# Variance of y from squares on ScalarE for the two last tiles, and a newly searched order, in a fused attention and feed-forward block

## The chip, the cores and the metric

The kernel runs on all 8 cores of one Trainium2 chip. Each core takes 4 of the 32 sequences and holds a copy of the weights; the cores exchange nothing. The metric is the device time of the slowest core, in microseconds (us), as the median of several runs. In the profile PE is TensorE's matmul, PEld its weight load, DVE is VectorE, ACT is ScalarE, POOL is GpSimd and SP is SyncE.

## The reference

For each sequence of 256 tokens with 128 features:

```python
def _layernorm(x):                       # over the last axis, eps = 1e-5
    return (x - mean(x)) / sqrt(var(x) + eps)

def _L0_attn_ref(x, Wqkv, Wo):           # 8 heads of 64
    q, k, v = split(x @ Wqkv.T)          # per head
    q, k = q + pe, k + pe                # sinusoidal table
    probs = softmax(causal(q @ k.T / sqrt(64)))
    return concat(probs @ v) @ Wo.T

def _L0_ffn_ref(x, weight, aux_weight1, aux_weight2, bias):
    return tanh(x @ weight @ aux_weight1 @ aux_weight2 + bias)

x = x + _layernorm(_L0_attn_ref(_layernorm(x), Wqkv, Wo))
x = x + _layernorm(_L0_ffn_ref(_layernorm(x), ...))
```

Everything is float32.

## The kernel before

A sequence is a "batch" b = 0..3, with two tiles of 128 tokens (t = 0, 1). Four pairs of heads for each of four batches give 16 "units" u = 0..15. Every engine has one queue of steps, written out by hand as a list of calls in program order; an engine takes its next step only when the one ahead of it has been issued and its semaphores have come. So the order of the calls is the schedule. Tables at the head of the file say which engine does a step that several could do (`SCALED_BY`, `TURNED_BY`, `HEADS_BY` and so on) and which of the eight PSUM banks a product goes to (`QK_BANK` and so on). A bank is free again when its last reader is done, so TensorE also waits for readers of banks.

A unit passes through these steps. TensorE makes q and k (`make_qk`, lines 949, 953 and 958, three passes because weights and inputs are split into a high and a low part), DVE adds the position table and stores them (`keep_qk`, L672). TensorE makes the scores (`make_scores`, L975), DVE masks them and finds the row maxima (`row_max`, L684, four instructions with a read of the result each), ACT takes the exponentials and their sums (`exps`, L326, four with a read each). DVE inverts the sums (`invert_sums`, L690), and one of POOL, DVE or ACT multiplies the probabilities by them (`scale_probs`, L524, L697, L335). TensorE turns the probabilities (`turn_probs`, L986), ACT or DVE copies them out (`keep_turned`, L344, L706), TensorE makes the heads (`make_heads`, L998), and ACT or DVE copies these (`keep_heads`). The products of the values (`make_vals`, L966 to L968) are needed once per tile.

A batch ends with the output projection (`make_attn`, or `attn_tile` for the last batch, L923). Its weights were centred before (`center_wo`), so its rows have mean zero and its variance is a sum of squares, which ACT makes (`sum_squares`, L359). POOL raises the variance to the power -1/2 (`make_rstd`, L484), DVE scales and adds x (`make_x1`, L724). The result is called y here. Its variance comes from `stats_y` (L608) and `take_moments` (L615), both on DVE, and `make_rstd`; beside that TensorE turns y (`turn_y`, L1028), ACT or DVE copies it (`keep_y`, L366, L368) and TensorE multiplies it by the three fused matrices (`make_ffn`, L923). `add_bias` (DVE, L745), `tanh` (ACT, L373), statistics (DVE), `make_rstd`, a centring (`center_ffn`, L379 on ACT, L775 on DVE) and `make_out` follow. Only the last batch (`LAST`, b = 3) goes through this by single tiles; each of its tiles is stored as soon as it is done.

At the start, the weights come in four pieces. ACT rounds each to its high part (`round_w`, L299), and POOL or DVE makes the low part (`take_w_rest`, L473, L572). `make_vals` needs the last piece.

Of the kernel before, what the change touches and what calls it, by code (L numbers as in the profile page):

```python
# [14 lines left out]
P = 128  # L15
# [12 lines left out]
TURNED_BY = (  # L28
    "act", "act", "act", "act", "act", "act", "act", "act",
    "act", "dve", "act", "act", "act", "act", "dve", "act",  # L30
)
HEADS_BY = (
    "dve", "act", "dve", "dve", "act", "dve", "act", "dve",
    "dve", "act", "dve", "dve", "act", "act", "dve", "dve",
    "dve",
)
VALS_BY = ("act", "act", "act", "dve", "act", "dve", "act", "act")
W_LO_BY = ("dve", "pool", "pool", "pool")
X_HI_BY = ("act", "act", "act", "dve")
XN_BY = ("none", "pool", "pool", "pool")  # L40
FUSED_BY = ("dve", "act")
Y_BY = ("act", "act", "act", "act", "act")
FFN_NORM_BY = ("dve", "dve", "none")
CENTERED_BY = ("none", "none", "act", "dve", "act")
OUT_BY = ("pool", "dve", "dve")
QK_BANK = (4, 3, 0, 1, 6, 5, 4, 7, 6, 7, 1, 6, 7, 6, 6, 2)
SCORES_BANK = (4, 2, 2, 0, 2, 0, 2, 4, 2, 0, 2, 4, 0, 2, 0, 2)
TURNED_BANK = (0, 4, 4, 2, 0, 4, 0, 4, 4, 0, 4, 4, 2, 4, 2, 4)
HEADS_BANK = (6, 4, 5, 7, 6, 6, 5, 4, 7, 4, 5, 0, 6, 0, 3, 6)
VALS_BANK = (7, 4, 3, 7, 0, 7, 1, 6)  # L50
X_BANK = (1, 6, 6, 7)
FUSED_BANK = (2, 6)
ATTN_BANK = (7, 6, 7, 3, 4)
Y_BANK = (6, 0, 1, 0, 5)
FFN_BANK = (7, 0, 2, 3, 5)
# [23 lines left out]
def build_block(nc, x, w_qkv_t, w_o_t, w_ffn, bias, out, H):  # L79
    B, T, E = x.shape  # L80
    D = w_o_t.shape[0] // H
    TT = T // P
# [18 lines left out]
    with ExitStack() as ctx:  # L101
# [85 lines left out]
        for i, n in enumerate(NORMED):  # L187
            norms[n]["stats"] = all_stats[:, i]

# [102 lines left out]
        def _(act):  # L292
# [63 lines left out]
            def sum_squares(b, t=None):  # L356
# [4 lines left out]
                ins.then_inc(squares_summed, 1)  # L361

# [33 lines left out]
            keep_vals(1, 0)  # L396
            keep_x_hi(2)
            keep_turned(0)
            keep_turned(1)
            exps(4)  # L400
            exps(5)
            keep_turned(2)
            exps(6)
            keep_vals(2, 0)
# [6 lines left out]
            keep_turned(5)  # L411
            keep_turned(6)
            keep_heads(4)
            keep_turned(7)
            exps(10)
            exps(11)
            exps(12)
            keep_turned(8)
            sum_squares(0)
            exps(13)  # L420
            keep_fused(1)
            keep_heads(6)
            keep_y(0)
            keep_turned(10)
            exps(14)
            keep_turned(11)
            sum_squares(1)
            tanh(0)
            keep_vals(3, 0)
            exps(15)  # L430
            keep_heads(9)
            keep_turned(12)
            keep_turned(13)
            keep_vals(3, 1)
            keep_y(1)
            scale_probs(15)
            sum_squares(2)
            tanh(1)
            keep_turned(15)
            keep_heads(12)  # L440
            keep_heads(13)
            sum_squares(LAST, 0)
            keep_y(2)
            sum_squares(LAST, 1)
            keep_y(LAST, 0)
# [10 lines left out]
        def _(pool):  # L456
# [20 lines left out]
            def make_rstd(name, b, t=None):  # L477
                n = norms[name]
                if name == "attn":
                    pool.wait_ge(squares_summed, part(b, t) + 1)  # L480
                else:
                    pool.wait_ge(n["moments_taken"], part(b, t) + 1)
# [46 lines left out]
            take_w_rest(1)  # L529
# [4 lines left out]
            scale_probs(0)  # L534
            make_rstd("x", 2)
            norm_x(2)
            scale_probs(1)
            scale_probs(2)
            scale_probs(3)
            scale_probs(4)  # L540
            make_rstd("x", 3)
            norm_x(3)
            scale_probs(5)
            scale_probs(6)
            center_wo()
            center_first()
            scale_probs(8)
            scale_probs(9)
            make_rstd("attn", 0)
# [694 lines left out]
```

## Time and profile before

| | before |
|---|---|
| median of 3 runs | 76.73 us (76.58 to 76.94) |
| the profiled execution | 77.07 us |
| span of its slowest core | 75.3 us (the cores: 74.4 to 75.3) |
| mean granted TensorE clock of that core | 0.982 |
| PE busy | 66.8 us, 89% |
| DVE busy | 61.5 us, 82% |
| ACT busy | 55.9 us, 74% |
| POOL busy | 40.4 us, 54% |

The span runs from the first to the last instruction of a core; the profiled execution is longer than its span by what lies around it. Busy time is an average over stages with different limits, so the stages are shown apart below. TensorE's work is listed in blocks in the chain of waits: a row there is a time, a length and a line, with the number of matmuls.

### The profile page before, as it was taken

How to read it: one execution, taken by the hardware profiler on the slowest of the kernel's cores; microseconds unless marked ns; L12 is line 12 of the kernel's file. 1: busy time of each engine (PE TensorE's matmuls, PEld its weight loads, DVE VectorE, ACT ScalarE, POOL GpSimd, SP SyncE). 2: the span in 40 equal slices, each digit the busy share in tenths (PEclk: the TensorE clock that was granted, in tenths of full speed). 3: DMA queues.
4: the chain of work that ended last, by engine and by line, in shares of the span. 5: the costliest groups of instructions: out<-in, count | busy, mean ns of one | idle time of the engine just before them, and what ended most of it. 6: DMA issues, size and time to landing. Idle time of an engine off the chain costs nothing.

```text
span 75.3 us, 2104 instructions; the slowest of 8 cores (74.4 to 75.3 us)
## 1 busy us (share of the span) xinstructions
PE 66.8 (89%) x692; PEld 55.7 (74%) x692; DVE 61.5 (82%) x273; ACT 55.9 (74%) x212; POOL 40.4 (54%) x64
## 2 busy tenths in 40 slices
PE   4958995999999999999999999999999999997200
PEld 3736884789888998767988997889867898794100
DVE  0074699989969999999989979989959639869980
ACT  3415329989899997999898999556997999236540
POOL 3142568699935959924049404729030843363860
PEclk9999999999999999999999999999999999999975
DMA  0768870000000000000000000000000002002004
GB/s 0 157 183 216 279 231 19 4 9 0 4 0 0 0 9 0 0 0 0 0 9 4 0 0 0 13 0 0 4 0 0 9 0 70 0 9 70 0 0 139
DMA packets 4027, 2.71 MB, mean 36 GB/s; under 512 B 432, under 2 KB 3760, under 8 KB 4016
## 3 DMA queue, kind: packets, MB, share of 16 engines
q1 hardware_dynamic: 3728, 2.49, 11.9%
q8 instruction: 6, 0.10, 0.5%
q10 hardware_dynamic: 288, 0.08, 0.5%
q14 instruction: 5, 0.04, 0.2%
HBM read 2.04 MB, written 0.52 MB: 34 GB/s over the span
## 4 chain that ended last, share of the span: by engine, by line
PE 71%; DMA 9%; DVE 6%; SPq 4%; POOL 2%; issue 2%; ACT 1%; DVEq 0%
PE banks L998 15%; PE banks L975 14%; PE banks L923 11%; PE banks L986 10%; DMA w_raw<-in_w_qkv_t 9%; PE banks L949 5%; PE banks L953 4%; PE banks L958 4%; PE banks L966 3%; PE banks L967 2%; PE banks L968 2%; SPq L269 2%; POOL w_lo L473 2%; DVE all_stats L608 2%; DVE ffn L745 1%
## 5 line engine op out<-in xcount | busy, mean ns | idle before, releaser
L326 ACT ACTIVATE probs<-banks,neg_max 128x256 f32<-128x256 f32 x64 | 26.2, 443 | 1.5 <-DVE neg_max L684 1.5
L684 DVE CUSTOM_DVE_ANT_0 banks<-banks,mask 128x256 f32<-128x256 f32 x64 | 20.8, 388 | 1.3 <-PE banks L975 1.1
L524 POOL TENSOR_TENSOR probs<-probs,inv_sum 128x512 f32<-128x512 f32 (+1 forms) x22 | 17.6, 829 | 4.5 <-DVE inv_sum L690 4.4
L326 ACT ACTIVATION_READ_ACCUMULATOR probs<-banks,neg_max 128x1 f32 x64 | 14.5, 227 | 0.0
L975 PE MATMUL banks<-qk 64*128 64x256 f32 (+1 forms) x128 | 13.2, 338 | 0.0
L344 ACT COPY pt<-banks 128x512 f32<-128x512 f32 (+1 forms) x28 | 11.9, 494 | 1.4 <-PE banks L986 1.4
L975 PEld LDWEIGHTS banks<-qk 64*128 64x128 f32 x128 | 10.7, 187 | 1.6 <-issue 0.2
L672 DVE TENSOR_TENSOR qk<-banks,pe 128x512 f32<-128x512 f32 x16 | 10.6, 679 | 1.5 <-PE banks L958 1.5
L998 PE MATMUL banks<-pt,vals 128*64 128x256 f32 (+1 forms) x128 | 11.4, 330 | 0.0
L998 PEld LDWEIGHTS banks<-pt,vals 128*64 128x64 f32 x128 | 8.0, 137 | 3.1 <-issue 0.4
L684 DVE DVE_READ_ACCUMULATOR2_ANT neg_max<- 128x1 f32 x64 | 9.0, 141 | 0.0
L986 PE MATMUL banks<-ident,probs 64*128 64x64 f32 x192 | 8.4, 227 | 0.0
L986 PEld LDWEIGHTS banks<-ident,probs 64*128 64x128 f32 x192 | 7.2, 138 | 1.2 <-issue 0.5
L923 PE MATMUL banks<-wo,heads_t 128*128 128x128 f32 x64 | 8.0, 276 | 0.0
L923 PEld LDWEIGHTS banks<-wo,heads_t 128*128 128x128 f32 x64 | 7.5, 192 | 0.2 <-issue 0.2
L484 POOL TENSOR_TENSOR attn_rstd<-attn_moments,half_power 128x2 f32<-128x2 f32 (+1 forms) x5 | 3.2, 636 | 8.1 <-ACT ffn_th L359 8.1
L949 PE MATMUL banks<-xt_hi,w_hi 128*128 128x256 f32 x32 | 7.1, 304 | 0.1
L953 PE MATMUL banks<-xt_lo,w_hi 128*128 128x256 f32 x32 | 6.5, 283 | 0.0
L958 PE MATMUL banks<-xt_hi,w_lo 128*128 128x256 f32 x32 | 6.3, 279 | 0.0
L949 PEld LDWEIGHTS banks<-xt_hi,w_hi 128*128 128x128 f32 x32 | 5.0, 188 | 1.2 <-ACT xt_hi L308 0.4
L484 POOL TENSOR_TENSOR y_rstd<-y_moments,half_power 128x2 f32<-128x2 f32 (+1 forms) x5 | 3.5, 712 | 4.3 <-DVE y_moments L615 4.3
L918 PE MATMUL banks<-warm 128*128 128x256 bf16 x24 | 4.7, 368 | 1.0 <-POOL warm L457 1.0
(84 smaller groups left out, 115.5 us busy)
## 6 DMA issues: line engine op xcount, KB each, us to landing
x_in<-in_x SPq DMA_DIRECT2D x4, 128.0 KB, 5.9
w_raw<-in_w_qkv_t SPq DMA_DIRECT2D x2, 256.0 KB, 5.9
out_x<-x SPq DMA_DIRECT2D x3, 128.0 KB, 1.9
w_raw<-in_w_qkv_t SPq DMA_DIRECT2D x2, 128.0 KB, 3.5
wo<-in_w_o_t SPq DMA_DIRECT2D x1, 256.0 KB, 6.8
w_ffn_sb<-in_w_ffn SPq DMA_DIRECT2D x1, 192.0 KB, 6.7
pe<-pe_table SPq DMA_DIRECT2D x1, 128.0 KB, 4.2
mask<-causal_mask SPq DMA_DIRECT2D x1, 64.0 KB, 4.9
```

The costliest lines, as they stand in the source:

```text
L326: ins = nc.scalar.activation(some[:, h, lo:hi], scores_place(u, h)[:, lo:hi], ACT.Exp, bias=neg_max[:, u, i:i + 1], scale=-1.0, accum_out= ...
L344: ins = nc.scalar.copy(to, source)
L524: ins = nc.gpsimd.tensor_tensor(some, some, inv, ALU.mult)
L672: nc.vector.tensor_tensor(qk[u][:, :, :], qk_place(u).rearrange("p (a t) -> p a t", a=2), pe[:, :].unsqueeze(1).to_broadcast([P, 2, T]), A ...
L684: ins = nc.vector.tensor_tensor_reduce(some, some, mask[:, t * P:2 * P], -SCALE, HIGHEST, ALU.add, ALU.min, neg_max[:, u, i:i + 1])
L923: return mm(to, lhs, rhs, **flags)
L949: mm(to, w_hi[:, f], xt_hi[b][:, :], start=(a == 0), stop=False, skip_group_check=True)
L953: mm(to, w_hi[:, f], xt_lo[b][:, :], start=False, stop=False, skip_group_check=True)
L958: ins = mm(to, w_lo[:, f], xt_hi[b][:, :], start=False, stop=True, skip_group_check=True)
L975: ins = mm(scores_place(u, h)[:, at:at + keys], qk[u][r, 0, q_lo:q_lo + P], qk[u][r, 1, 0:keys], start=(at == 0), stop=True, skip_group_ch ...
L986: ins = nc.tensor.transpose(turned_place(u, f)[:, n * D:(n + 1) * D], some[r, h, lo:lo + P], ident[r, r])
L998: ins = mm(to[h * D:(h + 1) * D, :], vals[b][:, s, f:f + D], rhs[slot][:, h, :], start=(s == 0), stop=(s == 1))
```

## The change

The variance of y of the two tiles of the last batch is taken as that of the attention output already is: ACT squares y less its mean and sums the squares (`square_y`). The mean of y is that of x, since the projection adds rows of mean zero, so ACT needs only the mean of x, scaled and signed (`y_shift`, one small instruction behind `sum_squares` for each tile). `stats_y` and `take_moments` of those two tiles leave DVE. All the tables of engines and banks are new, and so are the lists of calls on ACT, POOL, DVE and TensorE; the list of SP with its loads is unchanged. The table that says where x is normalised (`XN_BY`) is the same as before: batches 1 to 3 on POOL.

```diff
+        y_shift = sb("y_shift", [P, B, TT])
+        y_shifted, y_squared = sem("y_shifted"), sem("y_squared")
...
                 ins.then_inc(squares_summed, 1)
+                if Y_STATS_BY[part(b, t)] == "act":
+                    one = slice(0, TT) if t is None else slice(t, t + 1)
+                    act.wait_ge(norms["x"]["moments_taken"], b + 1)
+                    nc.scalar.activation(y_shift[:, b, one], norms["x"]["moments"][:, b, one, 0], ACT.Identity,
+                                         bias=eps_root[:, 0:1], scale=-(float(P) ** -0.5)).then_inc(y_shifted, 1)
+
+            def square_y(b, t=None):
+                act.wait_ge(y_shifted, share(Y_STATS_BY, part(b, t)))
+                act.wait_ge(x1_made, part(b, t) + 1)
+                for i in tiles(t):
+                    ins = nc.scalar.activation(ffn_th[b][:, i, :], x1[b][:, i, :], ACT.Square, bias=y_shift[:, b, i:i + 1],
+                                               scale=float(P) ** -0.5, accum_out=norms["y"]["moments"][:, b, i, 1:2])
+                ins.then_inc(y_squared, 1)
...
-    "pool", "pool", "pool", "pool", "pool", "pool", "pool", "dve",
-    "pool", "pool", "dve", "pool", "pool", "dve", "dve", "act",
+    "pool", "pool", "pool", "pool", "pool", "pool", "pool", "pool",
+    "pool", "pool", "pool", "pool", "dve", "pool", "pool", "act",
...
+Y_STATS_BY = ("dve", "dve", "dve", "act", "act")
...
             tanh(2)
+            square_y(LAST, 1)
             keep_y(LAST, 1)
             tanh(LAST, 0)
+            center_ffn(2)
             tanh(LAST, 1)
-            center_ffn(2)
+            center_ffn(LAST, 0)
             center_ffn(LAST, 1)
```

Counted over the new lists: DVE scales one unit (four before), copies out five turned units (two before), six full heads (nine) and two batches of turned y (none), and does `center_wo`; POOL scales 14 units (11), loses `center_wo` and gains one `make_out`; ACT copies 11 turned units (14), nine full heads (six) and seven values (six).

TensorE at the start of the program, from `make_qk(3)` on. Lines 949 to 958 are q and k, 966 to 968 values, 938 the turned x, 975 scores. Before:

```order
L949 MATMUL banks<-xt_hi,w_hi 128x256 x2
L953 MATMUL banks<-xt_lo,w_hi 128x256 x2
L958 MATMUL banks<-xt_hi,w_lo 128x256 x2
L966 MATMUL banks<-w_hi,xt_hi 128x512
L967 MATMUL banks<-w_lo,xt_hi 128x512
L968 MATMUL banks<-w_hi,xt_lo 128x512
L966 MATMUL banks<-w_hi,xt_hi 128x512
L967 MATMUL banks<-w_lo,xt_hi 128x512
L968 MATMUL banks<-w_hi,xt_lo 128x512
L938 MATMUL banks<-ident,xn 128x128 x2
L975 MATMUL banks<-qk 128x256 x2
L975 MATMUL banks<-qk 128x128 x2
```

The same place in TensorE's new list (lines 968 to 977 are q and k, 985 to 987 values, 957 the turned x, 994 scores):

```order
L968 MATMUL banks<-xt_hi,w_hi 128x256 x2
L972 MATMUL banks<-xt_lo,w_hi 128x256 x2
L977 MATMUL banks<-xt_hi,w_lo 128x256 x2
L994 MATMUL banks<-qk 128x256 x2
L994 MATMUL banks<-qk 128x128 x2
L985 MATMUL banks<-w_hi,xt_hi 128x512
L986 MATMUL banks<-w_lo,xt_hi 128x512
L987 MATMUL banks<-w_hi,xt_lo 128x512
L985 MATMUL banks<-w_hi,xt_hi 128x512
L986 MATMUL banks<-w_lo,xt_hi 128x512
L987 MATMUL banks<-w_hi,xt_lo 128x512
L957 MATMUL banks<-ident,xn 128x128 x2
```

The scores of unit 2 have moved from behind the turned x to ahead of the first values.

DVE in the middle of the program, before, between the row maxima of units 9 and 10: the mean of the projection's weights, heads, `scale_probs(7)` (probs7), heads, an inversion of sums.

```order
L594 TENSOR_SCALAR wo_mean<-wo_mean 128x4
L711 COPY heads_t0<-banks 128x256
L697 TENSOR_TENSOR probs7<-probs7,inv_sum 128x2x256
L697 TENSOR_TENSOR probs7<-probs7,inv_sum 128x2x128
L711 COPY heads_t0<-banks 128x256
L690 RECIPROCAL inv_sum<-row_sum 128x4
```

DVE now, behind the row maxima of unit 11: `keep_turned(6)` (pt00, pt10), `invert_sums(9)`, `center_wo`, then q and k of units 13 and 14.

```order
L733 COPY pt00<-banks 128x512
L733 COPY pt10<-banks 128x256
L717 RECIPROCAL inv_sum<-row_sum 128x4
L624 TENSOR_TENSOR wo<-wo,wo_mean 128x512
L699 TENSOR_TENSOR qk13<-banks,pe 128x512
L699 TENSOR_TENSOR qk14<-banks,pe 128x512
```

A scaling has left DVE here, and copies of turned probabilities and the centring of the projection's weights stand in the queue ahead of q and k.

ACT at the end of the program, before, from the first `sum_squares` of the last batch (ffn_th3, attn_moments) to the last centring; yt are copies of turned y, ffn_th tanh, ffn_n centred results:

```order
L359 ACTIVATE ffn_th3,attn_moments<-banks,eps_root 128x128
L366 COPY yt2<-banks 128x256
L359 ACTIVATE ffn_th3,attn_moments<-banks,eps_root 128x128
L368 COPY yt3<-banks 128x128
L373 ACTIVATE ffn_th2<-ffn2 128x256
L368 COPY yt3<-banks 128x128
L373 ACTIVATE ffn_th3<-ffn3 128x128 x2
L379 ACTIVATE ffn_n2<-ffn_th2,ffn_moments 128x128 x2
L379 ACTIVATE ffn_n3<-ffn_th3,ffn_moments 128x128
```

ACT now, from the copy of turned y of batch 2 to the last tanh:

```order
L382 COPY yt2<-banks 128x256
L362 ACTIVATE ffn_th3,attn_moments<-banks,eps_root 128x128
L368 ACTIVATE y_shift<-x_moments,eps_root 128x1
L362 ACTIVATE ffn_th3,attn_moments<-banks,eps_root 128x128
L368 ACTIVATE y_shift<-x_moments,eps_root 128x1
L375 ACTIVATE ffn_th3,y_moments<-x13,y_shift 128x128
L384 COPY yt3<-banks 128x128
L389 ACTIVATE ffn_th2<-ffn2 128x256
L375 ACTIVATE ffn_th3,y_moments<-x13,y_shift 128x128
L384 COPY yt3<-banks 128x128
L389 ACTIVATE ffn_th3<-ffn3 128x128
L395 ACTIVATE ffn_n2<-ffn_th2,ffn_moments 128x128 x2
```

The copy of y of batch 2 has moved ahead of the first sum of squares, two squares of y (x13) and two shifts have come in, and the centring of batch 2 now stands between the two last tanh.

## Rows read from the trace of the kernel before

**Rows 1.** Stages: window, then PE, PEld, DVE, ACT, POOL busy (instructions), clock, DMA share, GB/s.

```profile
24.00:32.00 8.00, 8.00 (x96) 6.93 (x96) 7.88 (x37) 7.58 (x31) 7.15 (x11) 1.00 0.01 2
32.00:43.00 11.00, 11.00 (x131) 9.36 (x132) 10.63 (x54) 10.36 (x45) 5.07 (x7) 1.00 0.01 2
...
52.00:66.60 14.60, 14.60 (x170) 12.25 (x169) 11.77 (x53) 11.74 (x44) 5.48 (x8) 1.00 0.04 11
```

**Rows 2.** Timeline at the start: start, length, engine, line, out<-in, [idle before <-releaser].

```profile
11.55 1.28 POOL L473 TENSOR_TENSOR w_lo<-w_raw,w_hi 128x512 fp32r<-128x512 f32 x1 [0.53 <-ACT w_hi L299]
...
11.73 0.40 PE L958 MATMUL banks<-xt_hi,w_lo 128*128 128x256 f32 x2
...
12.97 0.47 PE L966 MATMUL banks<-w_hi,xt_hi 128*128 128x512 f32 x1 [0.84 <-POOL w_lo L473]
```

**Rows 3.** Chain that ended last: start, length, engine and line, number of instructions.

```profile
17.70 0.23 PE banks L958 x2
...
23.58 0.24 PE banks L949 x2
...
24.28 0.52 PE banks L986 x12
24.80 0.71 PE banks L975 x8
25.50 0.43 PE banks L949 x2
...
29.74 0.37 PE banks L986 x12
...
30.48 1.51 PE banks L975 x16
...
62.74 2.75 PE banks L998 x32
65.49 1.11 PE banks L923 x8
```

**Rows 4.** Timeline of ACT in the middle: `exps(5)`, `keep_turned(2)`, `exps(6)`.

```profile
24.29 0.49 ACT L326 ACTIVATE probs<-banks,neg_max 128x256 f32<-128x256 f32 x1
...
25.87 0.90 ACT L344 COPY pt<-banks 128x512 f32<-128x512 f32 x2
26.60 0.54 ACT L326 ACTIVATE probs<-banks,neg_max 128x256 f32<-128x256 f32 x1
```

**Rows 5.** Timeline of DVE: `row_max(5)`, the next inversion, `keep_turned(9)`.

```profile
23.23 0.41 DVE L684 CUSTOM_DVE_ANT_0 banks<-banks,mask 128x256 f32<-128x256 f32 x1
...
24.44 0.18 DVE L690 RECIPROCAL inv_sum<-row_sum 128x4 f32<-128x4 f32 x1
...
47.35 1.01 DVE L706 COPY pt<-banks 128x512 f32<-128x512 f32 x2
```

**Rows 6.** Timeline of POOL and of DVE: two scalings on DVE, and POOL's `center_wo`.

```profile
34.86 1.04 POOL L503 TENSOR_TENSOR wo<-wo,wo_mean 128x512 f32<-128x512 f32 x1 [2.38 <-DVE wo_mean L594]
...
35.02 1.76 DVE L697 TENSOR_TENSOR probs<-probs,inv_sum 128x512 f32<-128x512 f32 x2
...
42.98 1.02 DVE L697 TENSOR_TENSOR probs<-probs,inv_sum 128x512 f32<-128x512 f32 x2
```

**Rows 7.** Timeline of the last tile, ACT and DVE.

```profile
66.63 0.37 ACT L359 ACTIVATE ffn_th<-banks,eps_root 128x128 f32<-128x128 f32 x1 [2.02 <-PE banks L923]
...
68.23 0.29 DVE L608 BATCH_NORM_STATS2 all_stats<-x 128x6 f32<-128x128 f32 x1
...
69.07 0.42 ACT L373 ACTIVATE ffn_th<-ffn 128x256 f32<-128x256 f32 x1 [0.18 <-DVE ffn L745]
...
71.03 0.31 ACT L373 ACTIVATE ffn_th<-ffn 128x128 f32<-128x128 f32 x1 [0.21 <-DVE ffn L745]
71.25 1.15 ACT L379 ACTIVATE ffn_n<-ffn_th,ffn_moments 128x128 f32<-128x128 f32 x3
...
72.49 0.68 DVE L781 SCALAR_TENSOR_TENSOR x<-ffn_n,ffn_rstd,x 128x128 f32<-128x128 f32 x2
```

More of the change, by code:

```diff
@@ L833, in _ @@
             keep_heads(0)
             row_max(9)
-            mean_wo()
+            keep_fused(0)
             keep_heads(2)
-            scale_probs(7)
-            keep_heads(3)
+            keep_qk(12)
             invert_sums(8)
             row_max(10)
+            keep_turned(5)
+            row_max(11)
+            keep_turned(6)
             invert_sums(9)
-            mean_first()
-            keep_qk(12)
+            center_wo()
             keep_qk(13)
-            row_max(11)
+            keep_qk(14)
@@ L846, in _ @@
             invert_sums(10)
+            invert_sums(11)
             row_max(12)
-            keep_fused(0)
-            scale_probs(10)
-            keep_qk(14)
+            keep_turned(9)
             row_max(13)
-            keep_heads(5)
-            invert_sums(11)
+            invert_sums(12)
+            keep_qk(15)
+            invert_sums(13)
+            scale_probs(12)
             make_x1(0)
-            keep_turned(9)
+            row_max(14)
+            keep_y(0)
+            invert_sums(14)
@@ L856, in _ @@
+            keep_turned(11)
+            row_max(15)
             stats_y(0)
-            keep_heads(7)
-            keep_qk(15)
+            keep_heads(8)
+            make_x1(1)
+            keep_heads(9)
             take_moments("y", 0)
-            invert_sums(12)
-            keep_vals(2, 1)
-            row_max(14)
-            row_max(15)
+            keep_heads(11)
+            stats_y(1)
+            take_moments("y", 1)
             add_bias(0)
-            invert_sums(13)
-            scale_probs(13)
@@ L867, in _ @@
-            invert_sums(14)
-            make_x1(1)
-            keep_heads(8)
-            stats_y(1)
-            keep_heads(10)
+            invert_sums(15)
+            keep_y(1)
             stats_ffn(0)
-            keep_heads(11)
-            take_moments("y", 1)
-            invert_sums(15)
-            scale_probs(14)
             take_moments("ffn", 0)
+            add_bias(1)
             norm_ffn(0)
-            add_bias(1)
-            keep_turned(14)
             stats_ffn(1)
+            take_moments("ffn", 1)
@@ L882, in _ @@
+            norm_ffn(1)
+            keep_turned(15)
             make_x1(2)
[L883 removed]
+            keep_heads(13)
             stats_y(2)
[L885 removed]
             keep_last_heads(0)
+            take_moments("y", 2)
             keep_last_heads(1)
[L888 to L890 removed]
             make_x1(LAST, 0)
[L892 removed]
             add_bias(2)
             make_x1(LAST, 1)
[L895 removed]
@@ new lines, in _ @@
+            turn_probs(8)
+            pe_eng.wait_ge(exps_done, 12)
+            make_scores(12)
+            pe_eng.wait_ge(pt_kept["act"], 6)
+            make_scores(13)
+            pe_eng.wait_ge(pt_kept["act"], 7)
+            turn_probs(9)
+            make_attn(0)
+            pe_eng.wait_ge(pt_kept["dve"], 3)
+            make_qk(15)
+            pe_eng.wait_ge(exps_done, 13)
+            make_vals(2, 1)
+            fuse(1)
+            make_heads(5)
+            pe_eng.wait_ge(exps_done, 14)
@@ new lines, in _ @@
+            make_heads(6)
+            pe_eng.wait_ge(qk_kept, 15)
+            make_heads(7)
+            pe_eng.wait_ge(qk_kept, 16)
+            pe_eng.wait_ge(heads_kept["act"], 4)
+            make_scores(14)
+            pe_eng.wait_ge(vals_kept["act"], 5)
+            pe_eng.wait_ge(fused_kept["act"], 1)
+            turn_probs(10)
+            pe_eng.wait_ge(x1_made, 1)
+            make_attn(1)
+            turn_y(0)
+            turn_probs(11)
+            pe_eng.wait_ge(exps_done, 15)
```

323 lines of the change are left out of this document (148 added, 175 removed).

## The prediction, made before the changed kernel ran

> **What bounds the kernel now.** I read the busy time by stages first. From 24 to 32 us TensorE is busy for 8.00 of 8.00 us, DVE for 7.88, ACT for 7.58; from 32 to 43 DVE for 10.63 of 11.00 and ACT for 10.36; from 52 to 66.6 both are at about 11.75 of 14.60 [rows 1]. So TensorE has no gap, and until 43 us DVE and ACT have almost none either; only late do they have a fifth to spare. The chain of waits, read next, says the same: it runs on TensorE from 12.97 us to 66.6 (65.49 + 1.11) [rows 2, 3]. What can move the time is therefore the start, the order of TensorE's blocks, any gap the new order opens, and the last tile, where the chain hops between engines from 66.63 until 73.17 (72.49 + 0.68) [rows 7].
>
> At the start TensorE ends `make_qk(3)` at 12.13 (11.73 + 0.40) and begins the first values at 12.97, released by POOL's low part of the last weights, which runs from 11.55 to 12.83 [rows 2]. That transfer and that step stay as they are.
>
> In the chain a block's length depends on what stood before it. Twelve turned pieces take 0.37 us behind another step of 64 rows and 0.52 behind one of 128; two products of q and k take 0.24 in one run and 0.43 behind a step of 64 rows [rows 3]. Going over to scores or turns costs 0.15, coming back 0.19.
>
> **Start.** The scores of unit 2 now stand ahead of the first values. Their q and k stand ready at about 12.1, because `keep_qk(2)` moves ahead of `row_max(1)` on DVE (the maxima of unit 1 then come while ACT still works on unit 0). Eight score matmuls take 0.71 [rows 3] and 0.15 for going over: 12.2 to 13.05, in a gap that was there anyway. The values start at about 13.05 instead of 12.97. Further on, TensorE has 0.71 less to do. `make_qk(5)` ended at 17.93 (17.70 + 0.23) [rows 3]. By the new order the values and the turned x last until 14.9, `make_scores(3)` until 15.7, `make_qk(4)` waits until 15.8 for ACT's copy of the first values (its bank), and `make_qk(5)` ends at 17.4: 0.5 ahead.
>
> **Switches.** Counted over the whole list from the first scores on, TensorE goes over to scores or turns 13 times (12 before) and comes back to 128 rows 11 times as before. One more at 0.15. The matmuls themselves are the same. If nothing waits, TensorE should end its heads 0.71 less 0.15, plus the 0.15 that the old gap hides, so about 0.7 earlier.
>
> **The middle, where nothing must wait.** I walked the new lists with the spacing of steps in the trace: exponentials of a unit 1.58 (24.29 to 25.87) and a turned pair on ACT 0.73 (25.87 to 26.60) [rows 4], maxima of a unit 1.21 (23.23 to 24.44), a turned pair on DVE up to 1.01 [rows 5] (0.93 to the next step's start, taken here). Three meeting points. The scores of units 7 to 9 ended at 31.99 (30.48 + 1.51) [rows 3]; now ACT's `keep_turned(4)` releases `make_scores(9)` at 30.4, and it ends at 31.15, with the same work done: 0.8 ahead. Further on DVE carries more than before: three more turned pairs (0.93 each) and `center_wo`, against two scalings fewer. With `center_wo` at 0.7 its `row_max(13)` ends at 45.2, `exps(13)` at 46.3 and `keep_heads(5)` and `sum_squares(0)` at 48.0; POOL then makes the reciprocal root and DVE `make_x1(0)` until 49.45. TensorE comes to `make_attn(1)`, which needs that x1 for its bank, at 49.4. So here the lead is just kept, without slack. Behind the waiting x1 stand, on DVE, `row_max(14)` and with it `exps(14)` and the last scores (0.8 of slack), and behind the waiting reciprocal root, on POOL, `scale_probs(11)` (1.2 of slack). Then every wait has 0.4 us or more (`keep_turned(14)` and `keep_turned(15)` before heads 14 and 15 are the closest, 0.5 and 0.6; DVE reaches the latter only after `norm_ffn(1)`, which waits for POOL's `make_out(0)` and a reciprocal root). The heads of unit 15 ended at 65.49 (62.74 + 2.75) [rows 3]; by the walk they end at 64.75.
>
> **`center_wo` on DVE.** No row shows it there. The scaling of the same shape is its nearest row. Two scaling instructions took 1.02 together with POOL idle, and 1.76 when the first began 0.16 after POOL's `center_wo`, which held POOL until 35.90 [rows 6]: 0.74 more, DVE stood still for POOL. So `center_wo` costs between 0.7 (two thirds of 1.02, by the sizes of the two instructions) and 1.4 (0.7 and 0.74). Now it stands right behind `invert_sums(9)`, which is what releases POOL's `scale_probs(9)`; DVE's next instruction follows at once, POOL's after a semaphore, so I take 0.7 and let POOL be the one that waits.
>
> The Trainium skill (SBUF — State Buffer, Who interferes with whom) says that a DVE instruction with two SBUF inputs and a POOL instruction reading SBUF exclude each other for the whole instruction, and that whichever issues first wins. The trace agrees in the 0.74 us above [rows 6]. By it POOL's scaling of unit 9 would end near 41.9 instead of 41.4, still ahead of its use at 42.15; were POOL first, this would be the slower rival below.
>
> What leaves DVE for POOL (three scalings) is free as long as POOL has time: it was busy for 5.07 of 11 us between 32 and 43 [rows 1].
>
> **The last tile.** TensorE now turns y of batch 2 between the two parts of the first output tile, and ACT copies it ahead of the first sum of squares. That sum began at 66.63 [rows 7], 1.14 behind the heads; now two turns (0.22) come between and ACT's copy (about 0.27), so it begins near 66.24: of 0.74 only 0.39 is left. Then DVE loses the two statistics of y (0.29 each [rows 7]), two moments and a centring, over half a us of the old chain. Not all of it counts. `tanh(2)` moves from 69.07 [rows 7] to about 68.5, DVE then idles 0.3 until it may start its statistics, and the second `add_bias` of the last batch waits for the reciprocal root behind ACT's second square, until 70.1. Then ACT has both centrings of batch 2 (1.15 for three [rows 7], so 0.38 each) between the two last tanh: the last one begins at 70.8 against 71.03 [rows 7]. From there centring, reciprocal root and the last output take as long as before less the DVE centring: the last output ends near 72.7 instead of 73.17.
>
> **The sum.** 0.74 at the heads, less 0.35 at the first sum of squares, plus 0.1 from DVE's lighter end: 0.5 of the 75.3 us span. The profiled execution took 77.07, so 76.57; the median of the runs was 0.34 below it (76.73), so 76.2 us, 0.7% less.
>
> Bounds of the added instructions: of each tile a square and a shift. Those of the first tile fall while ACT would wait for `make_x1`. Those of the second cost between nothing, if they run beside DVE's `make_x1` and `add_bias`, and 0.9 (0.37 for a sum of squares [rows 7] and half as much for its read, and 0.37 for the shift), if ACT is what all wait for; then the end would be 0.4 later than before, 77.1. I take what the walk gave, nothing but the later `tanh`, since ACT idled between its steps there.
>
> **Rivals.**
> 1. The lead is lost in the middle and the time stays. For it: DVE and ACT had 2 to 6% idle until 43 us [rows 1], a walk misses small waits, and 0.5 is only one third of a unit's exponentials. Against: after 52 us a fifth is free. A slip of 0.2 to 0.8 gives 76.4 to 77.0; middle 76.7.
> 2. Slower, by one mechanism: DVE's queue from 32 to 45 us. If POOL takes the port first, `center_wo` costs 1.4 instead of 0.7; the three turned pairs at 1.01 add 0.24; and the idle 0.37 of 11 us [rows 1] comes again. Together 1.3 later for `row_max(13)`, and so for the exponentials, the sum of squares, x1 of batch 0 and `make_attn(1)`, which has no slack. The end would be 0.8 later than before: 77.5. It decides as soon as that slip is over 0.5. Against: POOL is released only by the step just ahead of `center_wo`.
> 3. More gain: ACT's centrings of batch 2 fall into a wait, and the last tile keeps the full lead of 0.74 and DVE's 0.5: about 1.2 less, 75.5.
> 4. The change does not do what its words say: x of batches 1 to 3 is normalised on POOL before and after, by the same table. So nothing is won or lost by that part; it has no time of its own.
>
> **How the numbers follow.** The forecast, 0.4 to 0.9 less, gets 0.42; rival 1 gets 0.28, rival 2 gets 0.18, rival 3 gets 0.12. A measurement of this kernel can tell about 0.5%, 0.38 us, from no change. Faster holds the forecast less its edge, and rival 3: 0.52. Same takes rival 1 and that edge: 0.29. Slower is rival 2 with the end of rival 1: 0.19. The forecast's own range is 75.8 to 76.4. The range that holds 8 of 10 reaches through rival 1 into rival 2, and through most of rival 3: 75.6 to 77.1.
>
> **What would show it.** In the changed profile: scores of unit 2 ahead of the first values, with values still beginning at 13.0 (right if the idle of 0.84 before them is gone); `make_qk(5)` ending at 17.4; scores of unit 9 at 31.2; `center_wo` on DVE below 0.9; no idle of TensorE above 0.1 before `make_attn(1)`; heads of unit 15 at 64.8; first sum of squares of the last batch at 66.2; last output at 72.7. A TensorE with gaps over 0.5 us in sum after 13 us, or values that begin later than 13.3, would make it wrong, as would a last tile that is over 6.5 us from its first sum of squares to its last output.

## The result and the profile after

The changed kernel took 78.03 us (median of 4 runs, 77.87 to 78.17) beside 76.75 for the kernel before on the same chip: ratio 1.0165, interval 1.0129 to 1.0201. The forecast was 76.2, its range ended at 77.1. The whole interval lies above 1: it is slower by 1.3 us, and the forecast had the sign wrong. A few executions of these kernels run in a slow state, 1.5% or more above the fastest of the same kernel, and are left out of the ratios and their intervals.

Two lines of the page of each kernel hold the larger part of the cause; first the one after:

```profile
span 75.4 us, 2107 instructions; the slowest of 8 cores (74.7 to 75.4 us)
...
q8 instruction: 5, 0.08, 0.5%
```

and the one before (queue, kind: packets, MB, share):

```profile
span 75.3 us, 2104 instructions; the slowest of 8 cores (74.4 to 75.3 us)
...
q8 instruction: 6, 0.10, 0.5%
```

The slowest core's span is almost the same, 75.4 against 75.3 us. The profiled execution took 78.16 against 77.07. So what lies outside the span grew from 1.8 to 2.8 us, and in the other three runs after it was 2.67 to 2.79. The queue line shows what went missing inside the span: a packet of 16 KB (0.08 MB by five) of kind "instruction". The record of transfers has its times, in us from each core's first instruction:

```
sixth packet of queue q8, cores 0 to 7
before  66.7  66.5  66.2  66.4  67.1  67.0  66.2  66.2
after   76.4  70.5  77.1  76.9  76.7  76.9  76.8  70.0
```

On six cores it now comes 1.6 to 1.8 us behind the core's last instruction.

The span has a part of its own in the loss. Two stretches of TensorE's timeline (start, length, engine, line, out<-in, idle before and releaser), each on a core near the middle of its eight, show the start. After, core 6:

```profile
12.07 0.92 PE L994 MATMUL banks<-qk 64*128 64x256 f32 x8
12.93 0.50 PE L985 MATMUL banks<-w_hi,xt_hi 128*128 128x512 f32 x1
...
14.74 0.92 PE L994 MATMUL banks<-qk 64*128 64x256 f32 x8
15.76 0.51 PE L968 MATMUL banks<-xt_hi,w_hi 128*128 128x256 f32 x2
```

Before, core 7:

```profile
12.02 0.47 PE L966 MATMUL banks<-w_hi,xt_hi 128*128 128x512 f32 x1 [0.38 <-POOL w_lo L473]
...
13.80 1.58 PE L975 MATMUL banks<-qk 64*128 64x256 f32 x16
15.31 0.50 PE L949 MATMUL banks<-xt_hi,w_hi 128*128 128x256 f32 x2
```

On a typical core the gap ahead of the first values was 0.38 us, not the 0.84 of the slowest core [rows 2]. The scores of unit 2 now stand there and the values begin at 12.93, 0.9 later (0.7 by the medians below). And the scores of unit 3, left alone, take 1.02 until `make_qk(4)` begins (14.74 to 15.76), where the pair took 1.51.

The later stages on the profiled core (chain of waits: start, length, what, number):

```profile
17.48 0.23 PE banks L977 x2
...
29.59 2.27 PE banks L994 x24
...
48.09 0.72 ACT ffn_th L362 x4
48.87 0.70 POOL attn_rstd L507
49.68 0.62 DVE x L751 x2
50.34 2.05 PE banks L942 x16
...
62.85 2.75 PE banks L1017 x32
65.60 0.86 PE banks L942 x6
```

`make_qk(5)` ends at 17.71 (17.93 before), the scores of unit 9 at 31.86 (31.99), the heads of unit 15 at 65.60 (65.49 before) [rows 3]. Of the lead of 0.22, 0.13 is left at the scores of unit 9, and at the heads the new order is 0.11 behind. The last tile (timeline of ACT and DVE):

```profile
66.99 0.37 ACT L362 ACTIVATE ffn_th<-banks,eps_root 128x128 f32<-128x128 f32 x1
...
69.52 0.39 ACT L375 ACTIVATE ffn_th<-x,y_shift 128x128 f32<-128x128 f32 x1
...
71.38 0.29 ACT L389 ACTIVATE ffn_th<-ffn 128x128 f32<-128x128 f32 x1
...
72.64 0.68 DVE L808 SCALAR_TENSOR_TENSOR x<-ffn_n,ffn_rstd,x 128x128 f32<-128x128 f32 x2
```

First sum of squares to last output: 66.99 to 73.32, 6.33 us; before 66.63 to 73.17, 6.54 [rows 7].

As the slowest core changes from run to run, the medians over the eight cores of each profiled execution are steadier. They are used below (us, read from the records of all cores):

```
                       first   make_qk(5)  heads of 15  last     qk(5) to   heads 15
                       values  ends        end          output   heads 15   to output
before                 12.06   17.12       64.69        72.36    47.56      7.67
changed                12.78   17.29       65.24        72.96    47.95      7.72
e1  padded             12.78   17.29       65.22        72.94    47.94      7.72
e2  y on DVE           12.86   17.37       65.31        73.32    47.95      8.01
e3  before, squares    12.24   17.29       64.85        72.59    47.56      7.72
e4  scores 2 back      12.23   17.49       66.06        73.78    48.58      7.71
e7  before, w late     12.82   17.79       65.37        73.04    47.58      7.67
e8  padded, w late     13.02   17.49       65.41        73.12    47.93      7.71
e11 before, values     11.76   17.25       64.81        72.49    47.57      7.67
e12 and banks          11.67   17.07       64.66        72.33    47.61      7.67
e15 and sum later      11.46   16.80       64.39        72.06    47.59      7.68
```

The last two columns hardly move with anything but the order: 47.6 and 7.67 us in the old one, 47.9 and 7.71 in the new one (e2 and e4 change the order at one place and leave these values there). The start moves from one execution to the next: the kernels with the old start (the kernel before, e3, and e5 and e14 below) end `make_qk(5)` at 17.12 to 17.29, the changed kernel with e1, e9, e10 and e13 at 17.25 to 17.30.

### The profile page after: what moved, and what is told of

It reads as the page before. It is cut to its first block, busy times and chain, and to the rows that moved or that the text cites. A ratio compares the mean times of both kernels' runs of the same rounds, so it can differ in the third digit from the quotient of the medians.

```text
span 75.4 us, 2107 instructions; the slowest of 8 cores (74.7 to 75.4 us)
## 1 busy us (share of the span) xinstructions
PE 67.8 (90%) x692; PEld 56.6 (75%) x692; DVE 59.7 (79%) x265; ACT 56.0 (74%) x216; POOL 44.7 (59%) x70
## 4 chain that ended last, share of the span: by engine, by line
PE 72%; DVE 10%; ACT 6%; DMA 4%; POOL 3%; issue 2%; DVEq 0%; ACTq 0%
PE banks L1017 13%; PE banks L994 12%; PE banks L942 11%; PE banks L1005 9%; PE banks L968 6%; PE banks L972 5%; PE banks L977 4%; DMA x_in<-in_x 4%; PE banks L985 3%; PE banks L986 2%; PE banks L987 2%; DVE qk L699 2%; PE banks L957 2%; POOL attn_rstd L507 2%; DVE all_stats L634 2%
## 5 line engine op out<-in xcount | busy, mean ns | idle before, releaser
L547 POOL TENSOR_TENSOR probs<-probs,inv_sum 128x512 f32<-128x512 f32 (+1 forms) x28 | 22.8, 839 | 6.7 <-DVE inv_sum L717 6.7
L994 PE MATMUL banks<-qk 64*128 64x256 f32 (+1 forms) x128 | 13.7, 343 | 0.1
L347 ACT COPY pt<-banks 128x512 f32<-128x512 f32 (+1 forms) x22 | 9.5, 499 | 1.4 <-PE banks L1005 1.2
L937 PE MATMUL banks<-warm 128*128 128x256 bf16 x24 | 5.5, 408 | 1.0 <-POOL warm L476 1.0
L751 DVE SCALAR_TENSOR_TENSOR x<-banks,attn_rstd,x_in 128x128 f32<-128x128 f32 x8 | 2.5, 345 | 3.4 <-POOL attn_rstd L507 3.4
```

Of the source, the lines that this page charges most:

```text
L347: ins = nc.scalar.copy(to, source)
L547: ins = nc.gpsimd.tensor_tensor(some, some, inv, ALU.mult)
L994: ins = mm(scores_place(u, h)[:, at:at + keys], qk[u][r, 0, q_lo:q_lo + P], qk[u][r, 1, 0:keys], start=(at == 0), stop=True, skip_group_ch ...
```

## Experiments

### What lies outside the span

**e1.** Changed kernel, with waits on conditions long met behind TensorE's last product:

```
+            for _ in range(40):
+                pe_eng.wait_ge(qk_kept, 1)
+                pe_eng.wait_ge(qk_made, 1)
```

> The changed kernel with 80 waits on conditions long met behind TensorE's last product (its instruction list grows by 41 instructions). Theory A, the time outside the span comes from the sixth 16 KB packet of instructions being fetched behind the last instruction (in the changed kernel 77.1 us into core 2, 1.7 us behind the end of its span; in the kernel before 66.7): a longer list of TensorE brings that packet into the span, six packets of that queue stand there instead of five, run time minus span falls from about 2.7 to 1.8 us, the time to 77.1 (0.9 less). Rival B, the packet belongs to another engine, or the time outside comes from something else (two more semaphores, squares on ACT): the packet stays behind the end and the time at 78.0, or a little more if the padding itself is on the path.

Measured: ratio to the kernel before 1.0071 (1.0034 to 1.0108), instead of 1.0165. Run time minus span is 1.75 to 1.83 in all eight runs, and the sixth packet comes at 69.8 to 71.3 us, inside the span, on all cores. Adding work to TensorE alone took 0.7 us off: theory A. The packet belongs to TensorE's list of instructions.

**e9, e10.** The same with `range(10)` and `range(20)`.

> The changed kernel with 20 instead of 80 waits behind TensorE's last product (11 instructions more in its list, where e1 had 41). Theory A3, one fixed place in TensorE's list, a few instructions behind its last product, sets off the sixth packet; in e1 it came on most cores about 0.8 us behind the last product, well inside the padding, so 11 more instructions would not reach it: packet behind the end of the span, about 2.7 us outside, 78.0. Rival A4, any instruction behind the last product keeps TensorE's sequencer reading and sets it off: packet in the span, 1.8 us outside, 77.1 to 77.3.

> The changed kernel with 40 waits behind TensorE's last product (21 instructions more). Theory A3: this is near the place, so it may be reached on some cores and not on others; the time is that of e1 (77.1 to 77.3) if all reach it, 78.0 if one of the slowest does not. Rival A4: as e1.

Measured: 1.0059 (1.0022 to 1.0097) and 1.0060 (1.0025 to 1.0095); packet at 71.0 to 71.6 us on all cores of both, 1.75 to 1.92 outside the span. Eleven instructions do what 41 did, against the expectation of A3. The page of e9:

```profile
span 75.3 us, 2118 instructions; the slowest of 8 cores (74.8 to 75.3 us)
...
q8 instruction: 6, 0.10, 0.6%
```

**e5, e14, e13.** TensorE's list made shorter without changing its work, by merging warm-up products (here 18 fewer):

```
-            warm_up(19, 6)
+            for _ in range(9):
+                mm(banks[:, 6, :].rearrange("p (a b) -> p a b", a=2), warm[:, 0:P], warm[:, 0:256].unsqueeze(1).to_broadcast([P, 2, 256]), start=True, stop=True)
+            warm_up(1, 6)
```

> The kernel before with its first 19 warm-up products of 256 columns turned into 9 of 512 and 1 of 256: the same columns and the same busy time, but 18 instructions fewer in TensorE's list (1467 instead of 1485). Theory A1, what matters is where the last 16 KB block boundary falls in TensorE's list: in the kernel before the sixth packet comes at 66.7 us, some 25 instructions ahead of the last product, so with 18 fewer ahead of it the boundary slips to the last products or behind them; on most cores the packet comes behind the end of the span, run time minus span goes from 1.8 to about 2.7 us, the time to 77.7 (0.9 more than before). Rival A2, what matters is not the count but the order in which TensorE ends its work (turns and products of the last tile): nothing moves, packet at 66.7, time as before, within 0.2.

> The kernel before with 4 of its 19 warm-up pairs merged (4 products of 512 columns and 11 of 256): the same busy time, 8 instructions fewer in TensorE's list. By A5 there is a length between that of the kernel before (sixth packet at 66.6 us) and that with 18 fewer (no sixth packet) at which the boundary falls on the end and the kernel before pays as well: here, if it lies 1 to 8 instructions ahead of the last product, 2.7 us outside the span and 77.6 to 77.8; if it lies elsewhere, 1.8 and 76.8. By A2 nothing changes: 76.8.

> The changed kernel with its first 19 warm-up products of 256 columns turned into 9 of 512 and 1 of 256: the same busy time, 18 instructions fewer in TensorE's list. Theory A5, the cost arises only where a block boundary of TensorE's list falls between its last product and the end of the program: eleven instructions behind the last product bring the packet into the span (e9), and 18 fewer should push the boundary behind the end altogether, as in e5, where the sixth packet was not seen any more: 1.8 us outside the span, 77.2 to 77.4. Rival A2, the order in which TensorE ends decides: packet behind the end, 2.7 us outside, 78.0.

Measured: in the kernel before, with 18 or 8 fewer, no sixth packet is recorded at all, and the time stays (1.0009, 0.9990 to 1.0028; 1.0008, 0.9990 to 1.0027). Outside the span lie 1.76 to 1.96 and 1.80 to 1.98 us: at most 0.1 more. In the changed kernel 18 fewer also remove the packet:

```profile
span 75.4 us, 2089 instructions; the slowest of 8 cores (74.7 to 75.4 us)
...
q8 instruction: 5, 0.08, 0.5%
```

This is the same queue line as in the changed kernel itself; the difference is that nothing follows the span: 1.80 to 1.85 outside, ratio 1.0082 (1.0045 to 1.0119). So the cost arises when the packet is still fetched and comes behind the end. Earlier, or not at all, it costs nothing that these runs can tell. All 17 profiled executions agree: in the three where the packet comes behind the end of the slowest core (the changed kernel, e2, e4) 2.4 to 2.7 us lie outside the span, in the other fourteen 1.8 to 2.0. Whether the fetch itself takes this time, or something that goes with it at the end of the program, no run separates.

**e6.** Changed kernel with 38 more instructions at the start, `warm_up(38, 3, 128)` for `warm_up(19, 3)`.

> The changed kernel with its first 19 warm-up products of 256 columns turned into 38 of 128: the same columns, 38 instructions more in TensorE's list, all at the start, where TensorE waits anyway. Theory A1 (position of the block boundary): the sixth packet comes inside the span, near 67 us or earlier, run time minus span falls to 1.8, time 77.1, as with the padding behind the last product. Rival A2 (the order at the end): packet behind the end as in the changed kernel, 2.7 us outside, 78.0.

Measured: 1.0185 (1.0119 to 1.0251). In the profiled execution the packet comes at 69.8 to 72.2 us on seven cores, not near 67, and 1.82 us lie outside (its slowest core took 77.2); in the other three runs, whose packets are not on record, 2.37, 2.60 and 2.79. So A1 falls as it was put: the place is not just a count of instructions from the start. What sets it stays open. The length of the list against its end matters (e9, e13), but 38 more ahead of everything did not bring the packet in reliably, and the lists of the two kernels differ by one instruction only.

### The squares on ACT

**e2** puts the statistics of y of the two last tiles back on DVE in the new order (`stats_y` and `take_moments` of each tile into DVE's list, `square_y` out of ACT's); **e3** puts only the squares into the kernel before, with their shifts, and takes the same statistics off DVE; ACT's list of e3:

```
             sum_squares(LAST, 1)
+            square_y(LAST, 0)
             keep_y(LAST, 0)
             tanh(2)
+            square_y(LAST, 1)
             keep_y(LAST, 1)
```

> The changed kernel with the statistics of y of the two last tiles on VectorE again (bn_stats and bn_aggr of each tile between the two sums of x1, the two squares on ACT left out). Theory A (length of TensorE's list and where its end stands): nothing outside the span changes, run time minus span stays 2.7 us. Rival B (the squares and ScalarE's longer list cause the time outside): it falls to 1.8. Inside the span: the squares on ACT gave about 0.3 us in the last tile (first sum of squares to last output 6.23 against 6.54 us), so the span grows by 0.3 to 0.7 and the time goes to 78.3 to 78.7 by A, to 77.4 to 77.8 by B.

> The kernel before, its order kept, with only the squares of y of the two last tiles on ACT (one behind the last sum of squares of attention, the other behind the tanh of batch 2) and their statistics taken off VectorE. Theory A: the squares do not touch what lies outside the span, run time minus span stays 1.8 us; the span shrinks by 0.3 us at most: 76.4 (76.2 to 76.8). Rival B (squares, ScalarE's longer list or two more semaphores cost the time outside): 2.7 us outside, 77.4 to 77.8.

Measured: e2 1.0224 (1.0161 to 1.0287), with 2.44 to 2.74 us outside, so the squares have nothing to do with that. From the heads' end to the last output it takes 8.01 instead of 7.72 us. In the new order the squares are worth 0.3. e3: 0.9993 (0.9963 to 1.0024); 7.72 instead of 7.67. In the old order they are worth nothing. There the second x1 of the last batch begins 1.11 us behind the first with a statistic between them and 1.12 without it, since DVE then idles 0.21 us for TensorE's product ahead of `add_bias(2)` (e3, core 3). In the new order the two x1 begin 0.85 us apart, and 1.11 with the statistic back between them (e2, core 6), and TensorE's second turn of y waits for the second x1.

### The start

**e4.** Changed kernel, `make_scores(2)` back behind `turn_x(1)`, ahead of `make_scores(3)`; `row_max(2)` behind `keep_x_lo(1)`.

> The changed kernel with the scores of unit 2 put back behind the second piece of values and the turn of x 1, where the kernel before has them (and the row maxima of unit 2 behind x_lo of batch 1). Theory C, the gap before the first values is filled only on cores whose weights land late: on the cores where w_lo is in time nothing is lost or 0.2 us, on the late ones TensorE stands 0.5 to 0.8 us more ahead of the first values, so the span of the slowest core grows 0.2 to 0.6 us and the spread of the spans widens: 78.2 to 78.6. Rival D, the lead made there is lost in the middle on every core: the time stays at 78.0 within 0.15. What lies outside the span is not expected to change (2.7 us).

Measured: 1.0285 (1.0258 to 1.0312), 0.9 us slower than the changed kernel, on all cores alike (spans 75.8 to 76.3), more than either theory said. The first values begin 0.55 earlier, as C has it. The loss is further on (TensorE, core 7):

```profile
18.76 0.92 PE L994 MATMUL banks<-qk 64*128 64x256 f32 x8 [0.62 <-DVE qk L699]
```

The scores of unit 4 wait for DVE's `keep_qk(4)`, which stands behind the row maxima of units 2 and 3. The new order is built on early scores of unit 2; without them it holds TensorE up. So e4 does not tell what the step alone is worth.

**e7, e8** delay POOL's last low part of the weights on every core, in the kernel before and in the padded changed one:

```
+                if i == 3:
+                    half = slice(2 * F, 2 * F + F // 2)
+                    nc.gpsimd.tensor_tensor(spare[:, :], w_raw[:, half], w_hi[:, half].bitcast(F32), ALU.subtract)
```

> The kernel before with POOL's last low part of the weights held up by an extra subtraction of half its size into a spare tile (0.65 us by half of 1.28): the first values start later on every core. Theory C, the gap of 0.84 us before the first values that the prediction counted stands on the late cores only, and the new order fills it where weights land late: here every core waits, and the kernel before loses all of it, 0.5 to 0.7: 77.3 to 77.6. Rival D, the lead at the start is lost later anyway, so a lag there would be made up too: less than 0.3 slower.

> The changed kernel with the padding behind TensorE's last product and the same hold-up of the last low part of the weights. Theory C: the scores of unit 2 stand in that gap, TensorE comes to the first values at 12.8 us on a typical core and finds them at 12.65 to 12.8, so nearly nothing is lost: 0 to 0.25 over the padded changed kernel, 77.1 to 77.4, and so no slower than the kernel before with the same hold-up (by 0 to 0.4 us faster). Rival D: it loses the 0.6 us like the kernel before and stays 0.4 to 0.6 us above that one, 77.8 to 78.0.

Measured: e7 1.0081 (1.0055 to 1.0107), 77.5 us. Nearly all of the delay reaches the end: the first values begin 0.76 later and the last output comes 0.68 later (73.04 instead of 72.36), medians over the cores. TensorE's timeline on core 2:

```profile
12.87 0.47 PE L971 MATMUL banks<-w_hi,xt_hi 128*128 128x512 f32 x1 [0.98 <-POOL w_lo L478]
```

The four times of e8 lie far apart, 77.55 to 78.97, and give no ratio; by the medians over the cores the end moves from 72.94 to 73.12, so 0.18 of the same delay. That is theory C: the new order is worth about 0.5 us at the start where weights land late, and the typical core is not such a core. With the hold-up the two orders end alike (73.04 and 73.12).

**e11, e12, e15** fill the gap in the kernel before with products that belong there: values begin with the two products that need no low part of the weights (the three old products leave the list).

```diff
                 pe_eng.wait_ge(x_lo_kept, b + 1)
+                hi, lo, v = xt_hi[b][:, columns(t)], xt_lo[b][:, columns(t)], w_pieces[-1]
+                if b == 0:
+                    pe_eng.wait_ge(w_hi_made, 4)
+                mm(vals_place(b, t), hi, w_hi[:, v], start=True, stop=False)
+                mm(vals_place(b, t), lo, w_hi[:, v], start=False, stop=False)
                 if b == 0:
                     pe_eng.wait_ge(w_lo_made[W_LO_BY[3]], share(W_LO_BY, 3))
...
+                mm(vals_place(b, t), hi, w_lo[:, v], start=False, stop=True).then_inc(vals_made, 1)
```

e12 also swaps banks 0 and 1 with 2 and 3 in all that comes after the scores of unit 1, so that the scores of unit 2 no longer wait for the exponentials of unit 1; e15 also moves `sum_first()` on DVE from between `row_max(0)` and `row_max(1)` to behind `keep_qk(7)`.

> The kernel before, with the three products of values in another order: x_hi by w_hi, x_lo by w_hi, and only then the wait for the low part of the weights and x_hi by w_lo. The idle time ahead of the first values (0.38 us on a typical core, 0.84 on the one of rows 2) is filled with two products of the values themselves (0.47 us) instead of with the scores of unit 2, and no pair of blocks is broken. Theory E, TensorE's queue is the bound and what it gains at the start it keeps unless a partner holds it: 0.2 to 0.5 us less, 76.2 to 76.5. Rival F, the next waits take it back (the scores of unit 2 need the exponentials of unit 1, for their bank, until 13.7 us, and began at 13.8 already): no change, 76.6 to 76.8.

> As e11, and the scores of units 2 and 3 change banks, so that unit 2 needs only q and k of units 2 and 3 out of their banks (13.6 us) and unit 3 waits for the exponentials of unit 1. If F is what held e11, this gives 0.1 to 0.3 us more than e11: 76.1 to 76.5. If e11 already gained its 0.4, no difference. If the partners (DVE and ACT, 95% busy until 43 us) are the bound, both stay at 76.7.

> The kernel of e12 (own products of values in the gap, banks of the scores of units 2 and 3 changed) with DVE's sum of the first feed-forward weights moved from between the row maxima of units 0 and 1 to behind q and k of unit 7, so that q and k of units 2 and 3 leave their banks 0.2 us earlier. Expected: scores of unit 2 at 13.6 instead of 13.9 us, and if TensorE keeps it, the end 0.1 to 0.3 us ahead of e12: 76.3 to 76.6, 0.3 to 0.7% under the kernel before. If ACT and DVE hold it, as e12: 76.6 to 76.8.

Measured: e11 1.0004 (0.9966 to 1.0041): rival F. Values begin 0.3 earlier and the next wait takes it back (TensorE, core 4):

```profile
14.13 1.58 PE L977 MATMUL banks<-qk 64*128 64x256 f32 x16 [0.26 <-ACT probs L326]
```

e12 0.9972 (0.9941 to 1.0003): that wait is gone, and `make_qk(5)` ends 0.05 ahead of the kernel before, less than it moves from one execution to the next. e15 0.9966 (0.9946 to 0.9986), 76.57 us beside 76.86: `make_qk(5)` ends 0.32 ahead, and 0.30 of it is there at the last output. So a lead made at the start does reach the end in that order, whose middle takes 47.59 us as in the kernel before (47.56). e15 beats both kernels, if by little: 0.3% under the kernel before with an interval that lies below 1, where the change is 1.65% over it.

## Why the prediction was wrong, step by step

The forecast for the profiled execution was 76.57, and it took 78.16: 1.6 us more. Of these, 0.9 lie outside the span, which the sum held fixed; 0.3 at the start; 0.5 in the middle, where the walk had no waits; and the last tile gave 0.2 back. The larger part is shown by runs (e1, e9, e10, e13); the start by e7 and e8 and the records of all cores; the middle is read from the traces alone.

**What lies outside the span (0.9 us, not a term of the sum).** "The profiled execution took 77.07, so 76.57" took the 1.8 us outside as fixed. They were not: 2.8. By ratios, a longer or shorter list of TensorE takes off 0.8 to 1.1% (1.0165 to 1.0059 in e9, 1.0082 in e13), 0.6 to 0.8 us. Nothing in the rows chosen showed it; the queue line of the page and the times of its packets would have shown only that a sixth packet came some 8 us ahead of the end.

**Start (sized on the wrong core).** The step said 0.5 ahead at `make_qk(5)`. It was 0.22 on the profiled core, and on the typical one there was none (17.29 against 17.12, and 17.19 to 17.29 in e3, e5 and e14 with the old start). The row was right [rows 2], but it is the row of the slowest core, whose weights landed late; the first values of the eight cores began between 11.99 and 12.97, five of them by 12.1. "0.71 less to do" failed too: the pair of scores took 1.51, the single one 1.02, part of it the wait for ACT's copy that the prediction had named. So 0.49 less, for 0.86 put in front.

**Switches and the middle.** From `make_qk(5)` to the heads of unit 15 both orders issue the same products, and the forecast was 47.35 us (64.75 less 17.4) where the old order took 47.56. It took 47.89 on the profiled core (65.60 less 17.71), 47.95 on the typical. Most of the miss lies early: from `make_qk(5)` to the scores of unit 9 the forecast was 13.75 (31.15 less 17.4), and it took 14.15. Counted in the records of all cores, each block from its start to the start of the next, 45 blocks became 48: the turned pieces take 7.49 instead of 7.00 (12 pieces 0.51 and 0.53 ahead of the scores of units 4 and 5, where 0.42 was usual, and 0.69 ahead of `make_attn(1)`), the output, feed-forward and fusing products 7.13 instead of 6.86, the scores 9.04 instead of 8.93; values and turns of x and y give back 0.6 of these 0.9. The walk's error was that it put no wait ahead of the scores of units 4 and 5 and none at `make_attn(1)`. Over the usual lengths (0.42, and 0.52 ahead of `make_attn(0)`) these three places lose 0.09, 0.11 and 0.17, together as much as the whole net. The records show whom the first two wait for: ACT. Its `exps(2)` ends at 18.09 and its copy of values at 22.74, TensorE's list waits for them just ahead of these scores, and the scores start 0.05 us later, on each of the eight cores, in e9 and e13 too (profiled core):

```profile
17.84 0.25 ACT L329 ACTIVATION_READ_ACCUMULATOR probs<-banks,neg_max 128x1 f32 x1
18.14 0.92 PE L994 MATMUL banks<-qk 64*128 64x256 f32 x8
...
22.15 0.59 ACT L319 COPY vals<-banks 128x512 f32<-128x512 f32 x1
22.79 0.92 PE L994 MATMUL banks<-qk 64*128 64x256 f32 x8
```

As an idle time the trace shows only the wait at `make_attn(1)`:

```profile
50.34 0.82 PE L942 MATMUL banks<-wo,heads_t 128*128 128x128 f32 x5 [0.15 <-DVE x L751]
```

That the place without slack would be this one was right, though TensorE and x1 both came to it 0.8 later than forecast. Which block cost what was read and not tested by a run. The net is 0.3 to 0.4. The sign that the prediction named for it, gaps of over 0.5 us in sum after 13 us, did not tell of it: up to the heads the trace shows 0.15, since a matmul's modelled end covers a small wait, and the other 0.98 lie in the last tile, where the kernel before had 0.70.

**`center_wo` on DVE.** Right: 0.66 us (0.7 taken, 1.4 the other bound), and DVE goes on at once.

```profile
40.40 0.66 DVE L624 TENSOR_TENSOR wo<-wo,wo_mean 128x512 f32<-128x512 f32 x1
```

POOL, released by the step ahead of it, began 0.16 later and had to share:

```profile
40.56 3.54 POOL L547 TENSOR_TENSOR probs<-probs,inv_sum 128x512 f32<-128x512 f32 x4 [2.96 <-DVE inv_sum L717]
```

Four such scalings took 3.18 on core 7 of the kernel before (from 17.73), so 0.36 went to POOL, which had the time; it is the first of the four that is longer, 1.39 to 1.40 instead of 1.04, on all eight cores. The Trainium skill (SBUF — State Buffer, Who interferes with whom) has it that the engine that issues first holds the port; this place agrees, and POOL's loss of 0.36 is less than the 0.5 that the prediction had by that page. Rival 2 did not come: DVE's queue was not late at x1 of batch 0, it stood idle for POOL's reciprocal root, behind heads that TensorE made late.

```profile
49.68 0.61 DVE L751 SCALAR_TENSOR_TENSOR x<-banks,attn_rstd,x_in 128x128 f32<-128x128 f32 x2 [1.55 <-POOL attn_rstd L507]
```

**The last tile.** Sizes near: first sum of squares to last output was to shrink from 6.54 to 6.46, and was 6.33; the heads' end to the first sum of squares was to take 1.49 and took 1.39. The whole stretch is later because it starts later. The reason holds only in part: "over half a us of the old chain" was to leave with the statistics, but in the old order their going gains nothing (e3). In the new one it gains 0.3 (e2), which repairs what the new order costs there: 8.01 us without the squares against 7.67 in the old order.

**Rivals.** The span came nearest to rival 1, the lead lost in the middle, though on the typical core there was no lead to lose (e1, e9, e10 and e13, where only the span's part is left, are 0.6 to 0.8% over the kernel before: 77.2 to 77.4, a little beyond its 76.4 to 77.0). Rival 4 holds: x is normalised as before. The larger part of the time came from a mechanism that no rival had; the chance of 0.19 for slower was given for another reason.

## What to carry to other kernels

Ahead of a sum made on the slowest core, look at the same row on a typical core: a gap there may be that core's own, and work moved into it gains nothing on the others. Here the gap was filled with profit by products that stand next to it in the list anyway, and only once the next waits were moved along (e11 against e15). And read the time outside the span and the count of instruction packets on the page for every run: if a packet is missing in the span and the time outside has grown, a few idle instructions behind TensorE's last product, or a few fewer at its start, may be worth more than the edit.

## What the runs showed of the hardware

When a 16 KB packet of TensorE's instructions is fetched behind the last instruction, the run is longer: 2.4 to 2.9 us outside the span instead of 1.75 to 1.98. The same packet inside the span costs nothing visible: without any sixth packet the kernel before takes as long (1.0009 in e5, 1.0008 in e14). The Trainium skill (Runtime: NRT & Kernel Launch, Instruction fetch mechanics) says that an engine's instructions come in 16 KiB blocks through a queue of its own and that a boundary's cost is mostly hidden; the trace agrees for the packets beside running work and disagrees for a sixth behind it, which goes with 0.6 to 0.8 us of the run (e9, e13). Cores of one execution differ in it: in the changed kernel two of eight had the packet at 70 us, six behind the end.
